# A state-space layer's row loop in another order: x tiles activated ahead of the exponentials, the mask ahead of the taps, the running sums behind their projection

### Which function is being tuned?

```python
zxbcdt = einsum('btd,pd->btp', layernorm(x), W_in)      # z: 1024, xBC: 1152, dt: 16 columns
dt  = softplus(dt + dt_bias)
xBC = silu(conv_b + sum(xp[:, k:k + T] * conv_w[:, k] for k in range(4)))   # x: 1024, B: 64, C: 64
dA  = exp(dt * A)
h   = h * dA_t + dt_t * B_t * x_t;   y_t = h C_t        # 256 steps, 16 heads
y   = (y + D * x) * silu(z)
y   = y * rsqrt(mean(y * y) + eps) * norm_w
out = x_in + y @ W_out.T
```

### What was edited?

Four lists are reordered; no instruction is added or taken away. On ScalarE the SiLU of x tiles 6 and 7 and round 6's z SiLU come ahead of the first four heads' exponentials, each group of exponentials of this part comes a step later, and the running sums are taken behind the take of round 3. On VectorE the mask comes ahead of the taps of tiles 4 and 5, and the mask multiplications of head pairs 0 and 1 go from step 6 to step 7, those of pairs 2 and 3 behind the tail. On TensorE the turns of the second half come ahead of round 7 and the running sums behind round 3. On GpSimd the cuts of groups 0 and 1 come a step later.

```diff
@@ -405,8 +405,8 @@
                         low(n, k)
                         if k == 0:
                             cut(n, 3)
-                    if ahead and k in (4, 5, 7):
-                        cut(n + 1, {4: 0, 5: 1, 7: 2}[k])
+                    if ahead and k >= 5:
+                        cut(n + 1, k - 5)
 
             each_row(nc.gpsimd, row)
 
@@ -524,8 +524,6 @@
                     if ssm:
                         high(n, k)
                     if ahead:
-                        if k == 3:
-                            take_sums(m)
                         if k == 0:
                             take(m, 0, v)
                             dt_exp(m)
@@ -542,20 +540,21 @@
                         if k == 3:
                             conv_silu(m, v, 0, 1)
                             take(m, 3, v)
+                            take_sums(m)
                         if k == 4:
                             conv_silu(m, v, 2, 3)
                             take(m, 4, v)
                         if k == 5:
                             conv_silu(m, v, 4, 5)
                             z_silu(m, 5)
+                        if k == 6:
+                            conv_silu(m, v, 6, 7)
+                            z_silu(m, 6)
                             for h in range(BCAST):
                                 decays(m, h)
-                        if k == 6:
+                        if k == 7:
                             for h in range(BCAST, 2 * BCAST):
                                 decays(m, h)
-                            conv_silu(m, v, 6, 7)
-                            z_silu(m, 6)
-                        if k == 7:
                             z_silu(m, 7)
                 if ahead:
                     if load:
@@ -760,8 +759,8 @@
                         if k == 3:
                             conv(m, v, 3, (2, 3))
                         if k == 4:
+                            mask_g(m)
                             conv(m, v, 5, (4, 5))
-                            mask_g(m)
                         if k == 5:
                             scale_x(m, 0)
                             scale_x(m, 1)
@@ -777,20 +776,20 @@
                         mixed(n, 6)
                     if ssm and k == 2:
                         mixed(n, 7)
-                    if ahead and k == 6:
-                        mixed(m, 0)
-                        mixed(m, 1)
                     if load and k == 6:
                         norm_apply(m + 1)
                     if ahead and k == 7:
-                        mixed(m, 2)
-                        mixed(m, 3)
+                        mixed(m, 0)
+                        mixed(m, 1)
                         scale_x(m, 2)
                         scale_x(m, 3)
                 if ssm:
                     rms_first(n)
                 if load:
                     turn_low(m + 1)
+                if ahead:
+                    mixed(m, 2)
+                    mixed(m, 3)
 
             norm_stats(0)
             norm_scale(0)
@@ -943,17 +942,17 @@
                     if ssm:
                         products(n, k)
                     if ahead:
-                        if k == 3:
-                            running_sums(m)
                         if k == 4:
                             masked(m)
                         if k == 5:
                             turn_x(m, v, 0)
                             turn_x(m, v, 1)
-                        round_of(m, k)
                         if k == 7:
                             turn_x(m, v, 2)
                             turn_x(m, v, 3)
+                        round_of(m, k)
+                        if k == 3:
+                            running_sums(m)
                     if ssm and k > 0:
                         out_proj(n, k - 1)
                 if ahead:
```

### Where does the old version spend its time?

One profiled execution on the slowest core, in us unless ns is written; L12 is line 12 of the kernel. 1 busy time (PEld: TensorE's weight loads), 2 busy tenths in 40 slices (PEclk: granted clock), 3 DMA queues, 4 the chain that ended last, 5 costly groups with the idle time before them and its releaser, 6 DMA issues. The chain is left out here.

```text
span 1800.7 us, 30384 instructions
## 1 busy us (share of the span) xinstructions
PE 1552.2 (86%) x8720; PEld 1132.3 (63%) x8721; DVE 1187.2 (66%) x2321; ACT 898.2 (50%) x2052; POOL 941.7 (52%) x1101
## 2 busy tenths in 40 slices
PE   4699999999999989999973889999998837999994
PEld 3678878787878878877852455566565536434441
DVE  5587877887778977789834898889886665000000
ACT  3575766666666767667643434444433342322221
POOL 0144444544445434444453787878776406566653
PEclk9799999999999999999996999999998855999997
DMA  5222122222122221222217111222242166344442
GB/s 177 82 85 91 57 93 97 96 90 91 59 105 92 99 93 55 95 96 96 79 41 241 51 48 44 66 72 62 78 118 84 65 208 218 69 77 76 79 74 47
DMA packets 104505, 164.01 MB, mean 91 GB/s; under 512 B 30208, under 2 KB 56832, under 8 KB 104128
## 3 DMA queue, kind: packets, MB, share of 16 engines
q1 hardware_dynamic: 86224, 126.39, 21.6%
q0 software_dynamic: 9376, 19.55, 6.2%
q10 hardware_dynamic: 8784, 16.78, 2.5%
HBM read 125.91 MB, written 35.74 MB: 90 GB/s over the span
## 5 line engine op out<-in xcount | busy, mean ns | idle before, releaser
L1415 PE MATMUL conv_whole<-kv,toep 128*128 128x512 f32 x640 | 357.3, 641 | 24.0 <-DVE prods L1301 24.0
L820 PE MATMUL ring<-xn_hi,win_hi 128*128 128x256 f32 x1088 | 326.4, 300 | 5.1 <-DVE xn_lo L606 2.6
L820 PE MATMUL ring<-xn_lo,win_hi 128*128 128x256 f32 x1088 | 312.6, 287 | 0.0
L820 PE MATMUL ring<-xn_hi,win_lo 128*128 128x256 f32 x1088 | 311.7, 287 | 0.0
L377 POOL TENSOR_TENSOR yz<-ysum,zs 128x256 f32<-128x256 f32 x128 | 120.2, 939 | 311.9 <-DVE ysum L713 311.9
L619 DVE SCALAR_TENSOR_TENSOR xc<-xraw,convw,xc 128x256 f32<-128x256 f32 x384 | 239.1, 687 | 0.0
L1417 PEld LDWEIGHTS conv_half<-kv,toep 128*128 128x128 f32 x640 | 126.0, 197 | 161.9 <-issue 161.9
L820 PEld LDWEIGHTS ring<-xn_hi,win_hi 128*128 128x128 f32 x1088 | 212.1, 195 | 21.4 <-issue 12.0
L820 PEld LDWEIGHTS ring<-xn_lo,win_hi 128*128 128x128 f32 x1088 | 212.8, 196 | 0.8
L820 PEld LDWEIGHTS ring<-xn_hi,win_lo 128*128 128x128 f32 x1088 | 211.8, 195 | 0.0
L487 ACT ACTIVATE mix<-mix,cum_neg 128x256 f32<-128x256 f32 (+1 forms) x512 | 183.9, 442 | 5.6 <-POOL mix L398 5.3
(11 more groups left out here) (253 smaller groups left out, 3363.7 us busy)
## 6 DMA issues: line engine op xcount, KB each, us to landing
mix<-sums SPq DMA_DIRECT2D x64, 768.0 KB, 4.4
xt<-in_x SPq DMA_DIRECT2D x16, 512.0 KB, 3.6
xr<-in_x SPq DMA_DIRECT2D x16, 512.0 KB, 3.8
x<-xr SPq DMA_DIRECT2D x16, 512.0 KB, 2.8
ke<-in_ctx SPq DMA_DIRECT2D x32, 256.0 KB, 4.0
toep<-padded SPq DMA_DIRECT2D x32, 256.0 KB, 3.8
xn<-xn_b ACTq DMA_DIRECT2D x32, 256.0 KB, 2.0
out<-x SPq DMA_DIRECT2D x32, 256.0 KB, 3.5
```

What stands on the lines that cost most here:

```text
L820: mm = nc.tensor.matmul(out, l[a], r[b], start=i == 0, stop=i == len(pairs) - 1)
L1415: nc.tensor.matmul(yw[lb][:], toep[:, u, (lb - mb) * P:(lb - mb + 1) * P], kv[:, u, mb, 0:WB], start=mb == 0, stop=mb == lb)
```

### How fast was the old version?

| | before |
|---|---|
| median of 3 runs | 1800.82 us |
| profiled execution: its own time, span | 1802.44 us, 1800.7 us |
| TensorE matmuls busy (PE), whole kernel | 1552.2 us, 86% |
| VectorE busy (DVE) | 1187.2 us, 66% |
| ScalarE busy (ACT) | 898.2 us, 50% |
| GpSimd busy (POOL) | 941.7 us, 52% |
| the same four exponentials of two rows in succession start at | 457.65 us, 513.59 us |
| stretch 456 to 512 us: PE, DVE, ACT, POOL busy | 52.58, 44.87, 36.51, 25.45 us |
| granted TensorE clock in 400 to 456, 456 to 512, 512 to 568, 568 to 624 us | 1.00, 0.97, 0.97, 1.00 |

### What did the forecast say?

TensorE bounds the state-space rows by busy time, VectorE behind it. Net 1.1 us from the turns plus up to 1 us of half clock, less 0.9 to 1.5 us, over 15 rows, taken as 14 us: 1787 us, range 1768 to 1802.

### Faster or slower?

Change in run time: -2.4%.

The kernel after took 1758.08 us (median of 4 runs, 1757.49 to 1758.57) against 1800.69 us for the kernel before (4 runs, 1798.89 to 1803.28): a ratio of 0.9762, 95% interval 0.9745 to 0.9779.

What follows compares the result with a forecast made beforehand.

Steps and rivals of the forecast that it cites:

- TensorE's short waits for the mask and for dt: In the state-space rows: the change takes nearly all of them away, which alone doesn't shorten a row, VectorE being behind TensorE.
- The turns, net of round 7: Second turns: SiLU of x tiles 6 and 7 ends 4.2 us earlier, less round 7's 3.1 us; net about 1.1 us.
- VectorE's stretch from the first skip addition to the last taps: In each row: almost without a gap, 37.6 us, and left as long as it was by the change.
- The half clock: TensorE's matmuls behind the SiLU wait: a shorter pause should save up to about 1 us a row at half clock.
- Mask multiplications at the row's end: VectorE: 2.5 us move ahead of the next first skip addition, where 0.97 us were free; stretch 0.9 to 1.5 us later.
- a gain of one steady row by fifteen: State-space rows: 0.6 to 1.2 us a row makes 9 to 18 us over 15 rows, taken as 14.
- TensorE's three waits: State-space rows: waits for SiLU, mask and last dt step lose about 4 us of each 56 us row, 66 us together.
- The rival of the forecast: TensorE idles longer ahead of round 7, clock falls, each row loses 1 us: 1816 us; slower by over 0.2%: chance 0.15.

### Why the time fell by 42.6 us, and why the forecast was too small

A turn is TensorE's transpose of a tile. The first turns of a row take x tiles 0 to 3 and the second turns tiles 4 to 7; the next row's turns take the following row's input. Times within a row are counted from VectorE's first skip addition of that row.

**Main cause.** ScalarE's SiLU of x tiles 6 and 7 no longer stands behind exponentials and table loads. TensorE's second turns need these tiles in every row, and they started 45 us after the row's first skip addition; now they start at 39.6 us. With four heads' exponentials put back ahead of this SiLU, and nothing else changed, the kernel took 1866.85 us against 1758.08 us. With the turns behind round 7, as they were before, the same order alone made it 1821.62 us against 1763.50 us. Both prices hold one table load a row ahead of the SiLU that the kernel before didn't have, and the SiLU's move by itself, in the kernel before, was not run. The mask ahead of the taps and the sums behind their projection don't carry the gain: put into the kernel before by themselves they made it slower, 1816.38 us, and the change without them kept 30.6 us of it (1770.89 us). Of the 44.0 us between the two profiled executions 27.9 lie in the 14 rows that follow the first, 10.1 in the first row, and 7.8 in the long convolution, whose code is unchanged; all else took 1.8 us more.

**What sets a row.** The forecast said that TensorE's short waits for the mask and for dt cost nothing by themselves, because VectorE is behind, and that held: with both removed from the kernel before and nothing else changed, the wait ahead of the second turns grew from 1.9 to 3.6 us and the turns came no sooner. It did not say that the longer wait has a price of its own: spells at half clock behind it, and 1816.38 us.

**The turns, net of round 7: the term of the sum that was too small in the rows.** The mechanism was right: the SiLU comes earlier, and the turns with it. The forecast had the SiLU end 4.2 us earlier, charged 3.1 us for round 7, which the turns now precede, and was left with 1.1 us. The turns came 45.2 - 39.6 = 5.6 us earlier, and the turns of the next row, behind round 7 and the output projection in both kernels, moved from 49.0 to 46.2 us, 2.8 us. The charge for round 7 was nearly right (5.6 - 2.8 = 2.8 us). The 1.4 us missing in the 4.2 us came in pieces that the forecast had held fixed. VectorE's stretch from the first skip addition to the last taps shrank from 37.6 to 36.6 us, with three small instructions of 0.42 to 0.55 us in it now at 0.17 to 0.34 us; why they are shorter is open. And GpSimd's gate multiplication ahead of the SiLU fell from 1.39 to 0.96 us, as it no longer runs beside a mask multiplication.

**The half clock.** The forecast gave up to 1 us a row for it, and its sum took the whole of that. In the kernel before, seven spells below full clock lay between 90 and 906 us, in the kernel after none between 90 and 870. But only the spells behind the second turns cost the row anything: in four rows of fourteen the next row's turns came 5.3 us behind the second turns and not 3.7 or 3.8. That is 1.5 us each, or 0.4 us a row, less than half of what the forecast allowed. The other three fell where the next row's turns came no later for them. The Trainium skill, "TensorE: Matmul & The Clock Gate", Part 1, says that a hardware block sets TensorE's clock by how busy TensorE has been. The traces agree so far as half clock (1.2 GHz, a 512-column product every 0.43 us, against every 0.23 us at 2.4 GHz) stands behind the longest waits: with the exponentials put back first, the waits grew to 6.87 us, and fourteen such spells lay between 90 and 930 us, one a row.

**Mask multiplications at the row's end.** The forecast charged 0.9 to 1.5 us a row, and in the timeline the way from the next row's turns to the next first skip addition did grow, from 6.8 to 7.8 us and in every other row from 5.4 to 6.7, 1.1 us on average, though the two multiplications that moved took 1.8 us there and not 2.5. But moving the multiplications back ahead of the tail gave a row only 0.2 us, and the kernel took 1757.56 us: what VectorE wins there it waits out a little later, on dt of round 0 or at the head of its loop. Added up, 2.8 + 0.4 - 1.1 = 2.1 us a row, and 14 rows took 27.9 us less. The forecast had 0.6 to 1.2 us, 9 to 18 us over 15 rows.

**The first row, left out of the forecast: the second step that failed.** The forecast multiplied a gain of one steady row by fifteen. It also read TensorE's three waits, 66 us over the whole kernel, as 4 us in every row; 16.2 us of them stood in the first row, and the 14 rows behind it held 50.0 us. The row that is projected alone, before there is a row to work beside it, fell from 64.5 to 54.5 us, 10.1 us. Its SiLU and second turns, before and after:

```profile
71.07 2.87 ACT L487 ACTIVATE mix<-mix,cum_neg 128x256 f32<-128x256 f32 x8 [3.01 <-POOL mix L398]
...
78.37 0.72 ACT L461 ACTIVATE xc<-xc 128x256 f32<-128x256 f32 x2
...
79.14 1.97 PE L937 MATMUL turn<-ident,xc 128*128 128x128 f32 x8 [7.69 <-ACT xc L461]
```

```profile
67.42 0.72 ACT L461 ACTIVATE xc<-xc 128x256 f32<-128x256 f32 x2 [2.37 <-DVE xc L618]
...
68.19 1.97 PE L936 MATMUL turn<-ident,xc 128*128 128x128 f32 x8 [8.92 <-ACT xc L461]
```

Before, the SiLU stood behind exponentials that waited for GpSimd's cuts as well, whose spread sums have to come from memory: it started 49.9 us after the row's copy of dt, and 37.7 us after it now. TensorE's wait ahead of the turns is no shorter (8.92 us, 7.69 us before), as round 7 follows it now. In this row the mask and the sums count too: in the kernel before, by themselves, they took it to 61.3 us, and the change without them left it at 57.6 us. Nor is the row the same in every execution. With the turns behind round 7, and with the mask multiplications of pairs 2 and 3 ahead of the row's tail, it took 52.0 us; there TensorE's products took 0.28 us each from 28.5 us on, in the kernel after 0.41 us until 34.8 us. So 10 us is this row's gain to within 2 or 3 us, by an estimate from these rows. It stands beside a miss of 14 us in all the other rows.

**The long convolution, code unchanged.** It took 7.8 us less. Of eight profiled kernels that share its code (before, after and the six experiments), four took 447.6 to 448.2 us for its products, after among them, three took 455.4 to 455.9 us, before among them, and one 451.6 us. Read in stretches of 4 us from the first product to the last and summed as (1 - granted clock) x 4 us, the four fast ones lost 9.6 to 9.8 us each, the three slow ones 17.3 to 18.0 us, and the one between them 13.8 us. So the 7.8 us go with half-clock spells; what decides how many of them a kernel draws there was not tried and stays open. As far as is known that was luck. Without it the result would be near 1766 us, still just below the range.

**On the other side.** The rival of the forecast, TensorE idle for longer ahead of round 7 and at half clock in every row, needed a late SiLU. It is real, and dear, in the kernel that has one: a wait of 6.87 us in each row and a clock of 0.93 gave 1866.85 us. In the kernel after the wait there is 1.26 us and no spell follows it.

### What carries over to other kernels?

In an engine's in-order list, put first what the bounding engine waits for, and let work with slack stand behind it, table loads included; look for it at the wait that ends last in a row, as waits ahead of that one only move into it. Moving small waits together can make a kernel slower, because one long pause can draw half clock more often than the short ones did. And read the first and the last trip of a loop by themselves: here the row that fills the pipeline gave 10 of 43 us.

### What did the runs show of the hardware that had not been expected?

**A removed wait can cost time.** Taking away two waits of TensorE, for the mask and for dt, 24.2 us over 14 rows, made the kernel 15 us slower: the spells below full clock between 90 and 900 us went from seven to thirteen. The granted clock from 90 to 860 us, for the kernel before, for this kernel (mask and sums alone), for the kernel after and for the one with the exponentials first (busy us and instructions of TensorE's matmuls, TensorE's weight loads, VectorE, ScalarE and GpSimd, then clock, DMA share, GB/s):

```profile
90.00:860.00 770.00, 720.07 (x5238) 614.27 (x5237) 622.71 (x1286) 507.57 (x1214) 354.56 (x433) 0.98 0.25 87
```

```profile
90.00:860.00 770.00, 716.81 (x5116) 611.28 (x5116) 614.18 (x1272) 493.18 (x1179) 339.93 (x421) 0.96 0.24 86
```

```profile
90.00:860.00 770.00, 737.92 (x5443) 628.73 (x5443) 630.47 (x1346) 523.98 (x1252) 344.39 (x450) 1.00 0.26 92
```

```profile
90.00:860.00 770.00, 673.10 (x4767) 578.22 (x4766) 561.80 (x1188) 501.71 (x1138) 301.96 (x399) 0.93 0.23 81
```

**Who runs beside whom sets an instruction's length.** GpSimd's gate multiplication took 0.94 us on average before and 0.79 us after, for the same 128 x 256 elements; single ones took 0.73 us to 1.45 us. In the kernel before all 30 that took over 1.2 us had a mask multiplication of VectorE running when they started; in the kernel after one did. In the kernel with the exponentials first, 14 gate multiplications started 0.2 to 0.3 us ahead of a mask multiplication, and they took 0.72 or 0.73 us. VectorE's mask multiplications fell from 1.08 to 1.01 us. The Trainium skill, "GPSIMD Engine Reference", section 1, says in its table that GpSimd shares its SBUF interfaces with VectorE, with contention when a VectorE instruction has two SBUF inputs. The rows agree, as the mask multiplication reads two. The 128 gate multiplications together gave 19.4 us of GpSimd's time back without any instruction taken away.

**A table load is 1.28 us in place.** Between the last SiLU and the first exponential lies the load alone, in every row behind the first of the kernels before and after: it starts at most 0.03 us behind the instruction ahead of it, and the next one 0.02 us behind its end.

```profile
492.56 0.57 ACT L454 ACTIVATE zs<-ring 128x512 f32<-128x512 f32 x1
493.15 1.28 ACT L487 ACT_TABLE_LOAD   x1
494.44 2.88 ACT L487 ACTIVATE mix<-mix,cum_neg 128x256 f32<-128x256 f32 x8
```
